# Transfers of 125-row tiles issued as 112 rows and 13 rows in a graph-network kernel

**Trace summary.** The page is one execution under the profiler, slowest core; times in us unless marked ns, Lnnn a source line. Parts: engine busy times, 40 slices in busy tenths (PEclk is TensorE's granted clock), DMA queues, the critical chain, the costliest instruction groups (busy, mean ns, idle before and its releaser), DMA issues. The chain is left out here.

```text
span 4287.8 us, 105568 instructions
## 1 busy us (share of the span) xinstructions
PE 2739.1 (64%) x35364; PEld 2335.0 (54%) x35364; DVE 2747.3 (64%) x5976; ACT 1372.9 (32%) x4059; POOL 2377.7 (55%) x2008
## 2 busy tenths in 40 slices
PE   0465555555565377787777787777366666666663
PEld 0343344433443366676676676667366666666662
DVE  3877677777776445554455445545787777777777
ACT  0443333333333111111011111111355555555552
POOL 1267777777777355565565555555344444444442
PEclk9955555555555589898998888888688777777776
DMA  4443333333522488787788787786455555555553
GB/s 182 184 157 137 136 137 136 147 141 136 149 89 89 180 287 298 258 309 286 284 296 297 265 295 285 276 284 239 152 203 186 203 187 199 182 203 180 202 183 92
DMA packets 228040, 871.37 MB, mean 203 GB/s; under 512 B 89155, under 2 KB 148419, under 8 KB 182786
## 3 DMA queue, kind: packets, MB, share of 16 engines
q1 hardware_dynamic: 166914, 728.89, 47.8%
q10 hardware_dynamic: 9696, 96.89, 5.7%
q0 software_dynamic: 51232, 42.56, 3.3%
HBM read 670.80 MB, written 197.52 MB: 203 GB/s over the span
## 5 line engine op out<-in xcount | busy, mean ns | idle before, releaser
L705 POOL DMA_INDIRECT slot_table<-w_pay,w_slot x1568 | 1786.5, 1139 | 1117.6 <-PEq L1217 506.6
L1219 PE MATMUL pL<-p_parts,p_adj 128*128 128x144 bf16 x12250 | 976.3, 241 | 360.0 <-issue 254.2
L1219 PEld LDWEIGHTS pL<-p_parts,p_adj 128*128 128x128 bf16 x12250 | 883.4, 105 | 446.2 <-issue 440.7
L1031 PE MATMUL pA<-ohk,ohb 128*128 128x98 bf16 x3200 | 359.7, 274 | 516.7 <-ACT adj L1067 267.6
L1031 PEld LDWEIGHTS pA<-ohk,ohb 128*128 128x128 bf16 x3200 | 256.8, 131 | 649.2 <-ACT adj L1067 339.0
L1587 ACT ACTIVATE h_all<-c_rows,c_ac 128x48 f32<-128x48 f32 x2401 | 561.0, 323 | 70.4 <-DVE c_ac L1558 70.4
L1463 POOL TENSOR_TENSOR c_msg<-c_msg 128x637 f32<-128x637 f32 x196 | 232.7, 1187 | 617.9 <-DVE c_msg L1525 617.9
L1067 ACT ACTIVATE adj<-pA 128x392 bf16<-128x392 f32 x800 | 369.6, 494 | 525.3 <-remote 260.7
L792 ACT ACTIVATE w_hid<-w_pH,b1c 96x512 f32<-96x512 f32 x196 | 133.7, 682 | 909.5 <-PE w_pH L740 444.2
L1662 PE MATMUL cG<-c_tabp,c_ohT 128*128 128x81 bf16 x7056 | 376.2, 224 | 3.2 <-issue 1.6
L1662 PEld LDWEIGHTS cG<-c_tabp,c_ohT 128*128 128x128 bf16 x7056 | 353.2, 114 | 4.5 <-DVE c_msg L1525 2.2
(11 more groups left out here) (277 smaller groups left out, 3308.4 us busy)
## 6 DMA issues: line engine op xcount, KB each, us to landing
p_adj<-adj_table SPq DMA_DIRECT2D x250, 1568.0 KB
c_lanes<-lane_table SPq DMA_DIRECT2D x150, 768.0 KB, 6.5
adj_table<-adj ACTq DMA_DIRECT2D x50, 1568.0 KB
c_rows<-slot_table SPq DMA_DIRECT2D x255, 255.0 KB, 4.0
slot_table<-zero SPq DMA_DIRECT2D x42, 1249.5 KB
c_lanes<-lane_table SPq DMA_DIRECT2D x50, 832.0 KB
w_attr<-in_edge_attr_dram SPq DMA_DIRECT2D x49, 640.0 KB
slot_table<-w_pay,w_slot POOLq DMA_INDIRECT x1568
```

The costliest lines, as they stand in the source:

```text
L705: pool.indirect_dma_start(slotT, bass.IndirectOffsetOnAxis(ap=slot[:, t:t + 1], axis=0), pay[:, t, :], None, bounds_check=SLOTS - 1, oob_i ...
L1031: m = nc.tensor.matmul(pA[:, n % 2, j * KG:(j + 1) * KG], ohb[:, b % OB, g * (PT // 2) + j, :], ohk[:, b % OB, g * (PT // 2) + j, :])
L1219: x_ = nc.tensor.matmul(pL[:, half, o * H3:(o + 1) * H3], adj[:, q, n * P:(n + 1) * P], parts[:, n, :, :].rearrange("p t f -> p (t f)"), s ...
```

**Old kernel.**

- median of 3 runs: 4324.79 us
- the profiled execution, device time: 4289.53 us
- its span, first to last instruction: 4287.8 us
- TensorE's granted clock, mean over the span: 0.746 of full speed
- busy: PE, DVE, POOL, ACT: 64%, 64%, 55%, 32% of the span
- end of setup and indexing, from the span's start: about 160 us

**Task.**

```
row, col = concat(src, loops), concat(dst, loops)
deg  = segment_sum(1, col);  dinv = rsqrt(deg);  w = dinv[row] * dinv[col]
h = x
repeat 5:  h = 0.2 * segment_sum(w * h[row], col) + 0.8 * x
x = layernorm(x + h)

gate = silu(edge_attr @ W1.T + b1) @ W2.T + b2 + sum(emb[z[src]] * (emb[z[dst]] @ adaptW.T))
cw   = where(edge_weight < 6, 0.5 * (cos(pi * edge_weight / 6) + 1), 0)
msg  = gate * x[dst] * cw * node_vec[dst]
agg  = segment_sum(msg, src) / clip(segment_sum(node_vec[dst], src), 1e-8)
out  = layernorm(x + (layernorm(x + agg) * gamma + beta))
```

**Change tried.** Each transfer of a tile of 125 rows, and of the 124 rows of the two overlapping loads, becomes two: rows 0 to 111, and the rest (13 rows, or 12). That holds for the loads of `dst_sb`, `src_sb` and `ew`, for the eight key copies and for the cutoff table. What is moved, where to and from which queue stay as they were. The waits count the added transfers.

```diff
+    SPW = 112
...
-                        act.wait_ge(s_edge, 16 * (SH + 1))
+                        act.wait_ge(s_edge, 16 * (2 * SH + 1))
...
                         for n in range(SH):
-                            sp.dma_start(shifted[n, 0:E].rearrange("(p j) -> p j", p=SP_), key_sb[:, n * AL:n * AL + ST]).then_inc(s_edge, 16)
+                            to = shifted[n, 0:E].rearrange("(p j) -> p j", p=SP_)
+                            sp.dma_start(to[0:SPW, :], key_sb[0:SPW, n * AL:n * AL + ST]).then_inc(s_edge, 16)
+                            sp.dma_start(to[SPW:SP_, :], key_sb[SPW:SP_, n * AL:n * AL + ST]).then_inc(s_edge, 16)
...
-                        sp.dma_start(cwT.rearrange("(p j) -> p j", p=SP_), cw[:, :]).then_inc(s_st, 16)
+                        for a, b in ((0, SPW), (SPW, SP_)):
+                            sp.dma_start(cwT.rearrange("(p j) -> p j", p=SP_)[a:b, :], cw[a:b, :]).then_inc(s_st, 16)
...
-                        sp.wait_ge(s_st, 16)
+                        sp.wait_ge(s_st, 32)
...
-                        pool.wait_ge(s_edge, 16 * (SH + 1))
+                        pool.wait_ge(s_edge, 16 * (2 * SH + 1))
...
-                        dve.wait_ge(s_dst, 32)
-                        dve.wait_ge(s_src, 32)
+                        dve.wait_ge(s_dst, 48)
+                        dve.wait_ge(s_src, 48)
...
-                        dve.wait_ge(s_ew, 16)
+                        dve.wait_ge(s_ew, 32)
...
                                     for tile, table, s in ((dst_sb, dst, s_edges[0]), (src_sb, src, s_edges[1])):
-                                        act.dma_start(tile[0:SP_ - 1, :], bass.AP(table.tensor, 0, [[ST, SP_ - 1], [1, ST + HALO]])).then_inc(s, 16)
+                                        for a, b in ((0, SPW), (SPW, SP_ - 1)):
+                                            act.dma_start(tile[a:b, :], bass.AP(table.tensor, a * ST, [[ST, b - a], [1, ST + HALO]])).then_inc(s, 16)
                                         act.dma_start(tile[SP_ - 1:SP_, 0:ST], table[E - ST:E].rearrange("(o n) -> o n", o=1)).then_inc(s, 16)
-                                    act.dma_start(ew[:, :], edge_weight.rearrange("(p j) -> p j", p=SP_)).then_inc(s_edges[2], 16)
+                                    for a, b in ((0, SPW), (SPW, SP_)):
+                                        act.dma_start(ew[a:b, :], edge_weight.rearrange("(p j) -> p j", p=SP_)[a:b, :]).then_inc(s_edges[2], 16)
```

More of the change, by code:

```diff
@@ L62, in gnn @@
     SP_ = 125
+    SPW = 112
+    assert 0 < SPW < SP_ - 1
     ST = E // SP_
```

**After the run.** Change in run time: -0.97%.

The changed kernel takes 4283.44 us (median of 5 runs, 4275.0 to 4289.15); the kernel before took 4324.79 us (5 runs, 4311.28 to 4336.94). The ratio is 0.9903, 95% interval 0.9876 to 0.993, so 30 to 54 us less. The forecast was 4277.6 us, in a range of 4264 to 4302.

What follows compares the result with a forecast made beforehand. The first 160 us were taken as bound by weight loads, key copies, first fetches, then DVE. Gains of 8.9 + 39.3 - 1 = 47.2 us off 4324.8 gave 4277.6 us, range 4264 to 4302.

Steps and rivals of the forecast that it cites:

- step 1: Edge loads and setup: loads spread over more engines, weights land at 11.8 instead of 20.7 us, 8.9 us sooner.
- step 2: Key copies: 64 instead of 200 rows on the fullest engine, 21.1 us from issue to POOL's start instead of 60.4.
- step 3: POOL's start to DVE's loop: 13.5 us kept for the first group; loop starts 39.3 us sooner, DVE nearly the bound.
- step 4: DVE's group loop and behind it: 51.5 us kept, 1 us added for cutoff table and node types beside the zeros.
- the 6 us of latency and completion: Key copies: time taken beside moving the rows, chosen between 3 and 8 us.
- the rival of the colliding start: First groups: zeros, fetches, cutoff table and node types run together, 17 us go back, 4295 us; chance 0.08.
- wait of 3.6 us: DVE's loop: its wait for PE between two groups, which may vanish or come twice.
- Setup did move: Rival for the weight loads, that setup doesn't move: only 38.3 us gained, 4286.5 us; chance 0.16.
- the split brings nothing: Rival for the split transfers: both parts use the same engines, bytes take as long, 4325 to 4328 us; chance 0.04.
- the clock taking the gain back: Rival for propagation: TensorE granted less clock, up to 59 us more, 4337 us; chance 0.06, half of it slower.
- the offset of 35.3 us: Whole kernel: timed median stands this far above the profiled execution's 4289.5 us, taken as constant.

Runs made afterwards that it cites:

- the node types in two: Against the changed kernel, each 119-row load of node types issued as 112 and 7 rows: 4251.85 us against 4291.35 before, ratio 0.9913.
- both edits: Changed kernel plus node-type loads split in two and zeros written only after the first five fetches land: 4238.46 us against 4291.35 before, ratio 0.9888.

**Why the prediction was right, and where its sum was off.**

The mechanism was the one forecast; two sizes of the sum were off by more than 3 us and one partly made up for them. In the profiles, by the prediction's steps:

| term | forecast | measured |
|---|---|---|
| step 1, indexing starts sooner by | 8.9 | 4.1 (copies issued at 21.8 instead of 26.0) |
| step 2, copies to POOL's start | 21.1 | 23.25 |
| step 3, POOL's start to the loop | 13.5 | 17.05 |
| step 4, the loop | 51.5, and 1 more | 49.6 |
| degree table sooner by | 47.2 | 39.7 |

4.8 + 2.1 + 3.6 - 2.9 = 7.6 make up the difference of 7.5.

*Step 1* was the worst. It took ACT's rows at 0.25 us each, a number read with six or so engines busy, and divided their count by the new engines. The number itself was a little low, since it counts 27 small packets as rows (0.29 without them). With all sixteen busy a row took 0.48 us, so the loads, on sixteen engines instead of some 0.36 x 16 = 6 (ACT's share in the earlier trace rows), moved only 1.7 times as fast (223 GB/s against 131, the 1.29 + 0.02 MB in 10 us of the earlier trace rows). In 12 to 16 us SP's queue still moved 377 small packets, where step 1 had the loads gone by 8 us. That the weights wait behind rows fits what the runs show, and the node types in two showed it from the other side.

*Step 2* asked the right question, whether rows go as fast on sixteen engines as on five, and answered it with the zeros: 0.346 us for 9996 bytes, so 0.22 for 6400. Both numbers count small packets as rows. 8.86 MB are 886 rows of zeros, so 0.388 us each and 0.248 for 6400 bytes, as much as the 0.246 of the keys on five engines; so the answer drawn from the zeros would still have been yes. The keys on sixteen took 0.29. 64 x (0.29 - 0.236) = 3.5 us, 0.6 of them by the counting and the rest by the slower row. Of the 3.5, 1.3 were made up, since fewer than the 6 us of latency and completion were needed: 23.25 - 64 x 0.29 = 4.7. The zeros have 8 rows of 10 KB for an engine, and that was the wrong thing to scale. SP's sixteen issues took 17.8 us and not under 10; with the share at 0.99 beside them they look like waiting for room, which cost nothing.

*Step 3* was right that DVE becomes nearly the bound, but kept 13.5 us for the first group. The cutoff table and the node types, which before came after the copies in a full queue, now move beside the first fetches. Of the 17.05 us, 14.1 remain without the zeros, and 9.9 with the node types spread over more engines as well (both edits), so the traffic beside the fetches is the likely cause; its parts are not known to better than a few us. This is the rival of the colliding start, at a fifth of its price. The wait of 3.6 us before the third piece of node types became one of 1.65, and the loop was 1.9 us shorter.

*The rivals.* Setup did move, by less than half of what was said. That the split brings nothing, as the Trainium skill has it (DMA: Bandwidth & Descriptors, "Rules for kernel authors": two transfers to disjoint halves serialize on the same sixteen engines), is refuted for this tile: its premise, that each transfer spreads over all sixteen, doesn't hold for 125 rows, which used five. The rule of the Trainium skill for the count of engines (same page, "Why a DMA increments its semaphore by 16 and not by 1") held for 125 rows (share 0.32), for 124 (0.26, the slower kernel), for 112 with 13 (0.99), and for each of these alone (1.00 from 26 to 34 us and 0.84, 13 of 16 being 0.81, from 38 to 42 us, in the kernel with the 13-row parts last). Of the clock taking the gain back nothing is seen. From 1500 to 3000 us the granted clock was 0.89 in both the earlier trace rows, with 13274 products against 13394. The propagation took 1575.3 us against 1561.0, but 1571.7 in the second profile of the kernel before. The timed gain, 41.4 us, is that of the first stretch, 39.7, within its interval. The argument that the prediction had against this rival, timed runs that agree within 4 us, came from three runs; the five beside the result span 26.

*The profiled time* of the sum, 4242.3, was far off (4287.8), since the offset of 35.3 us, taken as constant, belonged to the group of runs that the first profile came from. The timed forecast, made against the median, didn't suffer from it.

**What to carry to other kernels.**

Read the DMA share as a number of engines before you judge a transfer slow: 0.31 during a transfer of 125 rows is five engines of sixteen, and the rows of a tile decide that. Try splitting such a tile at its largest multiple of 16 rows, with what is left in one more transfer: for 125 rows 112 and 13 gave the shortest wait of the splits tried, 124 and 1 made it worse, and a third part cost 8 us of waiting. Don't divide the rows by the new engines and keep the old time of a row: it grew by a fifth for writes and to about 1.7 times for loads once all sixteen were busy. And count small packets apart from rows before you divide a share by packets.

**What the runs showed of the hardware that wasn't expected.**

- With all sixteen engines busy, the rate fell with the number of consecutive rows of 6400 bytes that an engine gets from each transfer: 346 to 350 GB/s for 7 (and 1), 288 for 5 and 3, 227 for 4, 3 and 1, at shares of 0.89 to 1.00. A fixed cost per transfer doesn't explain it. The cause is open: which rows are read and written at the same time differs between these splits too, and no run separates the two.
- Loads of rows of 6848 and 6400 bytes came to 223 GB/s at a share of 1.05, while writes of 9996-byte rows reached 413 at 1.01.
- Adjacency had two levels by group of runs, 1311 to 1315 us in the group on one chip and 1328 to 1344 in those on two others, in programs whose code there is the same.
- From POOL's start to DVE's loop the first fetches took 9.9 to 18.2 us in kernels with the split copies, with the same fetches in all of them; what moved beside them differed.
